# Two layers of cross attention: closing work of a second-layer unit spread over more slots, and another order of loads and stores in the DMA queue

## The edit

Second layer: the pieces that close unit u - 1 are put into other slots of unit u. The first two products of the image softmax get a piece of their own (`image_scores`, piece "fuse", slot 1) with a semaphore of its own; the rest of it follows in slot 2, the shares and the first transposes in slot 3, the second transposes, the transposed weights and the block-diagonal values in slot 4, the product Mb in slot 5, and the two outputs in slots 6 and 7.

In SyncE's queue: the queries of chunk 0 are loaded in slot 3 (before: 5), those of chunk 1 in slot 8 between the keys of chunks 0 and 1 (before: 6), those of chunk 2 stay in slot 9. The result stores of the first layer are issued in slot 9 of the unit that closes it (before: 4 and 5). The shift rows stay in their slot (7 in the first layer, 8 in the second), so that the key stores of slot 5 stand right ahead of them.

```diff
--- before.py
+++ after.py
@@ -106,15 +106,23 @@
             out += [("op", u - 1, j - 4)]
     if u > B:
         if j == 1:
+            out += [("fuse", u - 1)]
+        if j == 2:
             out += [("soft", u - 1)]
-        if j == 2:
-            out += [("shares", u - 1), ("ot", u - 1, 0)]
         if j == 3:
-            out += [("ot", u - 1, 1), ("wt", u - 1), ("bd", u - 1)]
+            out += [("shares", u - 1)]
+        if j == 3:
+            out += [("ot", u - 1, 0)]
         if j == 4:
+            out += [("ot", u - 1, 1)]
+        if j == 4:
+            out += [("wt", u - 1)]
+        if j == 4:
+            out += [("bd", u - 1)]
+        if j == 5:
             out += [("mb", u - 1)]
-        if j in (5, 6):
-            out += [("op", u - 1, j - 5)]
+        if j in (6, 7):
+            out += [("op", u - 1, (6, 7).index(j))]
     if u < 0 and j == 8:
         out += [("shift", 0)]
     if (u, j) == (1, 3):
@@ -254,8 +262,8 @@
         ac_x, ac_c, ac_exp, ac_ph, ac_bg, ac_vs, ac_sr, ac_ot, ac_wt, ac_ex, ac_mb, ac_w, ac_set, ac_ip = (
             sem(f"ac_{n}") for n in ("x", "c", "exp", "ph", "bg", "vs", "sr", "ot", "wt", "ex", "mb", "w", "set", "ip"))
 
-        dv_q, dv_mx, dv_bg, dv_fix, dv_y, dv_nb, dv_o, dv_n2, dv_st, dv_sr, dv_ot, dv_op, dv_bd, dv_f, dv_wt, dv_set, dv_ip, dv_vg = (
-            sem(f"dv_{n}") for n in ("q", "mx", "bg", "fix", "y", "nb", "o", "n2", "st", "sr", "ot", "op", "bd", "f", "wt", "set", "ip", "vg"))
+        dv_q, dv_mx, dv_bg, dv_fix, dv_y, dv_nb, dv_o, dv_n2, dv_st, dv_sr, dv_ot, dv_op, dv_bd, dv_f, dv_wt, dv_set, dv_ip, dv_vg, dv_t = (
+            sem(f"dv_{n}") for n in ("q", "mx", "bg", "fix", "y", "nb", "o", "n2", "st", "sr", "ot", "op", "bd", "f", "wt", "set", "ip", "vg", "t"))
 
         po_y, po_rn, po_ip, po_set, po_v = (sem(f"po_{n}") for n in ("y", "rn", "ip", "set", "v"))
 
@@ -1021,7 +1029,7 @@
                         settled()
                         tt(n2[:, :, hs], ST[:, :, hs, 5], e2[:, :, hs], ALU.max).then_inc(dv_n2, 1)
 
-            def image_softmax(u):
+            def image_scores(u):
                 b, k = u % B, u - B
                 bc = lambda a: a[:, :, :, None].to_broadcast([128, 2, H, NIP])
                 pairs = lambda a: a[:, :, :, :].rearrange("p c h n -> p (c h) n")
@@ -1029,8 +1037,12 @@
                 dv.wait_ge(po_ip, 1)
                 tt(t1[:, :, :, :], ST[:, :, :, 0:NIP], bc(rn), MUL).then_inc(dv_st, 1)
                 dv.wait_ge(dv_st, k + 1)
-                then(tt(pairs(t1), pairs(t1), invip[:, None, NIP * b:NIP * b + NIP].to_broadcast([128, 2 * H, NIP]), MUL))
-                settled()
+                tt(pairs(t1), pairs(t1), invip[:, None, NIP * b:NIP * b + NIP].to_broadcast([128, 2 * H, NIP]), MUL).then_inc(dv_t, 1)
+
+            def image_softmax(u):
+                k = u - B
+                bc = lambda a: a[:, :, :, None].to_broadcast([128, 2, H, NIP])
+                dv.wait_ge(dv_t, k + 1)
                 tt(t1[:, :, :, :], t1[:, :, :, :], ipS[u % 3][:, :, :, :], ADD).then_inc(dv_f, 1)
                 dv.wait_ge(dv_f, 2 * k + 1)
                 then(nc.vector.tensor_reduce(mx[:, :, :], t1[:, :, :, :], AX, ALU.max))
@@ -1144,6 +1156,8 @@
                             normalize(*a)
                         elif what == "ot":
                             attention_back(*a)
+                        elif what == "fuse":
+                            image_scores(*a)
                         elif what == "soft":
                             image_softmax(*a)
                         elif what == "shares":
@@ -1163,6 +1177,7 @@
             normalize(U - 1, NG - 1)
             for part in range(2):
                 attention_back(U - 1, part)
+            image_scores(U - 1)
             image_softmax(U - 1)
             image_shares(U - 1)
             last_output(U - 1)
@@ -1358,7 +1373,7 @@
                                 store_keys(sp, dma, a[0], part)
                         elif what == "shift":
                             shift_rows(*a)
-                        elif what == "op":
+                        elif what == "op" and u > B:
                             result(*a)
                     if u == 0 and j == 8:
                         sp.wait_ge(lo_w["o0"], 1)
@@ -1386,10 +1401,18 @@
                     if u == B + 1 and j == 3:
                         load_ctx(B + 4)
                     if u + 2 < U:
-                        for m in {5: (0,), 6: (1,), 9: (2,)}.get(j, ()):
-                            load_queries(sp, dma, u + 2, m)
-                        for m in {8: (0, 1), 9: (2,)}.get(j, ()):
-                            load_keys(sp, dma, u + 2, m)
+                        if j == 3:
+                            load_queries(sp, dma, u + 2, 0)
+                        if j == 8:
+                            load_keys(sp, dma, u + 2, 0)
+                            load_queries(sp, dma, u + 2, 1)
+                            load_keys(sp, dma, u + 2, 1)
+                        if j == NP - 1:
+                            load_queries(sp, dma, u + 2, 2)
+                            load_keys(sp, dma, u + 2, 2)
+                    if 1 <= u <= B and j == NP - 1:
+                        for part in range(2):
+                            result(u - 1, part)
                     if u + 2 in (1, B, B + 1) and j == NP - 1:
                         load_ind(u + 2)
             load_residual(U - 1)
```

## The program it belongs to

```python
# first layer
q, k, v = split(x @ Wq.T), split(text @ Wk.T), split(text @ Wv.T)
out = attend(q, k, v) + attend(q, split(ip @ Wk_ip.T), split(ip @ Wv_ip.T))
x = out @ Wo.T + bo + x
# second layer
probs_t = softmax(q @ k_t.T * scale)
text_out = probs_t @ v_t
qsem = l2norm(probs_t @ text_ehs)            # per head, 512 wide
fused = q @ k_ip.T * scale + 0.5 * qsem @ l2norm(ip_ehs).T
ip_out = (softmax(fused) * spatial_mask) @ v_ip
x = (text_out + ip_out) @ W_out + b_out + x
```

## The kernel as it stood

| | before |
|---|---|
| median of three executions | 879.05 us (878.93 to 881.83) |
| profiled execution, its own time | 877.47 us |
| its span | 875.7 us |
| TensorE busy (matmuls) | 800.8 us, 91% |
| TensorE busy (weight loads) | 614.0 us, 70% |
| VectorE busy | 562.1 us, 64% |
| ScalarE busy | 431.6 us, 49% |
| GpSimd busy | 322.0 us, 37% |
| mean granted TensorE clock | 0.951 |
| moved by DMA | 96.96 MB |

### Its profile

How to read it: one execution, slowest core, us unless ns; L and a number is a source line. 1 busy time by engine, 2 the same in 40 slices (tenths; PEclk the granted TensorE clock), 3 DMA queues, 4 the chain that set the end, 5 groups by cost and what they waited for, 6 DMA issues and landing times.

```text
span 875.7 us, 18131 instructions
## 1 busy us (share of the span) xinstructions
PE 800.8 (91%) x6776; PEld 614.0 (70%) x6776; DVE 562.1 (64%) x1569; ACT 431.6 (49%) x922; POOL 322.0 (37%) x251
## 2 busy tenths in 40 slices
PE   5779799899999989999999999999999999989796
PEld 5667587677777767786876767777777777656465
DVE  4446354557465847667668579578496695596554
ACT  5234433545545454546565455465464554555451
POOL 4211102101011030103457365374373573664853
PEclk9688888999999989999999999999999999999899
DMA  8952823574626374654342343243241412301010
GB/s 265 232 163 87 215 85 94 136 198 135 167 88 170 97 188 142 153 146 118 102 111 83 100 93 122 62 97 105 76 126 55 120 46 77 93 2 33 1 31 16
DMA packets 80526, 96.96 MB, mean 111 GB/s; under 512 B 9824, under 2 KB 71224, under 8 KB 80440
## 3 DMA queue, kind: packets, MB, share of 16 engines
q1 hardware_dynamic: 79384, 94.82, 39.9%
q10 hardware_dynamic: 1056, 0.98, 0.4%
HBM read 57.71 MB, written 36.70 MB: 108 GB/s over the span
## 4 chain that ended last, share of the span: by engine, by line
PE 69%; DVE 11%; DMA 6%; SPq 4%; issue 4%; ACT 3%; POOL 1%; ACTq 0%; POOLq 0%; DVEq 0%
PE pB L346 22%; PE pB L467 13%; PE pB L426 5%; PE pB L452 5%; PE pB L549 5%; PE pPV L494 4%; PE pPV L489 4%; PE pPV L499 4%; DMA KP<-k0d 3%; PE pB L508 2%; PE pPV L485 2%; DMA QP<-mlo 2%; SPq L1289 2%; DVE Y L991 2%; DVE m_sb L974 1%
## 5 line engine op out<-in xcount | busy, mean ns | idle before, releaser
L1202 POOL TENSOR_TENSOR Y<-P,PH 128x512 f32<-128x512 f32 x160 | 202.7, 1290 | 224.8 <-ACT P L779 224.7
L991 DVE TENSOR_TENSOR Y<-pB,Y 128x512 f32<-128x512 f32 x160 | 105.9, 686 | 61.1 <-PE pB L467 43.3
L769 ACT ACTIVATE PH<-pB 128x512 fp32r<-128x512 f32 x160 | 86.5, 594 | 62.6 <-PE pB L452 56.0
L976 DVE TENSOR_REDUCE m_sb<-pB 128x2 f32<-128x504 f32 x160 | 107.0, 675 | 8.2 <-PE pB L426 8.2
L779 ACT ACTIVATE P<-pB 128x512 f32<-128x512 f32 x160 | 86.6, 597 | 49.7 <-PE pB L452 48.9
L467 PE MATMUL pB<-PH,wk 128*128 128x512 f32 x350 | 99.1, 420 | 7.3 <-ACT P L779 4.1
L693 ACT ACTIVATE Vs<-pPV 128x512 f32<-128x512 f32 (+1 forms) x80 | 39.3, 491 | 131.1 <-PE pPV L489 93.4
L779 ACT ACTIVATE P<-pB,ln 128x512 f32<-128x512 f32 x160 | 101.4, 694 | 0.0
L452 PE MATMUL pB<-QP,KP 52*128 52x256 f32 x640 | 82.7, 338 | 19.7 <-DMA QP<-mlo 17.0
L1178 POOL TENSOR_TENSOR klo<-xin,khi 128x256 fp32r<-128x256 f32 x18 | 13.1, 747 | 229.0 <-ACT khi L693 229.0
L426 PE MATMUL pB<-KP,QP 48*128 48x256 f32 x640 | 76.0, 317 | 21.0 <-DMA KP<-k0d 11.0
(11 more groups left out here) (165 smaller groups left out, 1545.8 us busy)
## 6 DMA issues: line engine op xcount, KB each, us to landing
QP<-q0d SPq DMA_DIRECT2D x64, 192.0 KB, 3.6
KP<-k0d SPq DMA_DIRECT2D x64, 192.0 KB, 4.2
c_sb<-in_cT SPq DMA_DIRECT2D x16, 512.0 KB, 4.6
q0d<-qhi SPq DMA_DIRECT2D x32, 256.0 KB, 2.5
k0d<-khi SPq DMA_DIRECT2D x30, 256.0 KB, 2.5
q0d<-qlo SPq DMA_DIRECT2D x16, 256.0 KB, 2.7
k0d<-klo SPq DMA_DIRECT2D x15, 256.0 KB, 2.8
QP<-q1d SPq DMA_DIRECT2D x32, 96.0 KB, 4.1
```

Of the source, the lines that this page charges most:

```text
L769: act(PH[:, q % HR, :, S * a:S * a + S], two(bank_of["sc", q, a], 128, 2), ACT.Exp, scale=0.25).then_inc(ac_ph, 1)
L976: nc.vector.tensor_reduce(m_sb[:, :, col], v[:, :, 0:TXT1], AX, ALU.max)
L991: tt(Y[:, p, dst, :], bank_of["gp", q, dst][:, :], Y[:, p, dst, :], MUL).then_inc(dv_y, 1)
L1202: tt(Y[:, p, :, ss], P[:, p, :, ss], PH[:, q % HR, :, ss].bitcast(F32), SUB).then_inc(po_y, 1)
```

## On the chip

Run time went down by 3.4%.

| | before | after |
|---|---|---|
| median of four executions | 879.85 us (878.93 to 881.83) | 849.61 us (847.41 to 854.29) |
| ratio, 95% interval | | 0.966 (0.9616 to 0.9705) |
| profiled execution, its own time | 877.47 us | 847.41 us |
| its span | 875.7 us | 845.6 us |
| TensorE busy | 800.8 us, 91% | 787.9 us, 93% |

The kernel is 3.4% faster. Both traces hold the same 6776 products, yet the busy time of TensorE fell by 12.9 us, beside 17.2 us of idle time: 30.1 us together, all of the span's difference.

What follows compares the result with a forecast made beforehand. TensorE, busy 91% of the span, was taken to bound the kernel. First-layer waits summed to 14.7 us, 11 kept, and the second layer counted 0 net, give or take 3: 868 us, 861 to 876 in 8 of 10.

Steps and rivals of the forecast that it cites:

- the sum: Whole kernel: 14.7 us of first-layer TensorE waits, 11 kept, plus 0 net in the second layer, for 868 us.
- The waits that go: First layer, waits for shift rows, 17.0 us in seven: 1.3 off the first unit's 5.60, 1.41 and 10.0 gone.
- The way there: First layer, DMA queue: the shift rows start 2 to 3.5 us sooner and land sooner by more than that.
- The waits for the keys: First layer, maxima for the keys: about 2 us go of the 4.12 us wait at 105.54.
- The discount: First layer: part of the 14.7 us turns into waits for other engines, so 11 us are kept.
- The clock: TensorE: its clock was named beside its idle time as there to win, with no size given.
- The second layer: Spreading the closing work takes a burst off VectorE (alo waits 3.9 us in five); 0 net, give or take 3.
- The strongest way to the other side: Slot 7's output costs 1.2 us of bank waits in seven units (8.4); keys eat first-layer gain but 4 us: 883 us.
- The other half of that way: First layer: the second chunk's keys, now behind its queries, eat all but 4 us of the gain.
- The result stores: First layer, DMA queue: moved out of the way, as part of the rows starting sooner; no size of their own.

## Looking back

### Why the prediction was wrong

Main cause: the kernel got faster by 30.2 us (879.85 to 849.61, ratio 0.966) mostly because TensorE no longer waits in the first layer for the shift rows of its queries. Those rows had been issued behind 768 KB of query loads; the new order of the DMA queue, run alone, gave 856.32 us against 878.13, ratio 0.9776. Each such wait of 2 us and more had been paid twice, as idle time and as a stretch of low clock behind it. I forecast 868 us (861 to 876), the right direction and a little over a third of the size. The step that failed is the sum: it holds idle time alone, with nothing for the clock, and 0 for the second layer.

**The waits that go: right in size.** I read 1.3 + 1.4 + 10.0 = 12.7 us off the waits for the rows. The trace after has 4.3 us of 17.0 left, 12.7 less. The cause, the queries in front of the rows, held too: with both chunks' queries put back ahead of the rows the kernel took 858.28 us, 8.7 us more than with the whole change. With chunk 1's alone it lost 1.1 us (850.75), within the spread of its runs.

**The way there: partly wrong.** I had the rows start 2 to 3.5 us sooner. They are issued 0.8 us behind the transposes of the maxima now, and were 1.3 to 1.5 us behind them in four of the units 2 to 6 and 3.4 us in the fifth. So in most units they start only 0.5 to 0.7 us sooner, and in one 2.6 us. The rest is the time to land: from the end of their issue to TensorE's start there were 4.4 us with both chunks' queries ahead and at most 3.2 without, although the rows were issued 0.8 us behind the transposes in both kernels.

**The waits for the keys: missed, small.** I took 2 us off one of 4.12 us. It was 3.5 us after. The sum of all waits for keys went from 11.0 to 10.9 us, since one in the start, ahead of the first unit, grew from 6.0 to 6.8 us.

**The discount: too large.** I kept 11 of 14.7 us, since TensorE would meet other producers sooner. In the units of the first layer the waits for rows and keys fell by 13.3 us (21.8 to 8.5) and the idle time by 12.1 us (25.2 to 13.1). So 1.2 us came back as other waits, not 3.7. As a forecast of the first layer's idle time alone, 11 us was nearly right.

**The clock: the missing term, and the largest error.** I named the clock as something to win and gave it no term. The granted clock rose from 0.951 to 0.966, and the same 6776 products took 787.9 instead of 800.8 us: 12.9 us, over two fifths of the gain. Of these, 9.5 us lie in the units of the first layer; the rest, 3.4 us, lies ahead of the first unit and in the last two, and isn't shown to come from the change. In the kernel before, a wait of 2.15 us ended at 237.4 us, the 7 us from 236.0 on had a mean clock of 0.65, and the stretch was 5.3 us longer than after the change. When the whole change was kept but the rows of four units were issued late, waits of 3.5 to 4.6 us each brought 12.4 us of slower products beside 16.0 us of idle time, and the kernel took 879.97 us. The granted clock of the kernel before had shown this: 0.81 and 0.84 between 60 and 160 us, where the waits were thickest.

The Trainium skill, in "TensorE: Matmul & The Clock Gate", section "HAM oscillation — how this bites in real kernels", describes this: a wait for a DMA lets TensorE's clock fall, the next block of products starts slow, and the time lost is the time at the low level times (1 - 1.2/2.4). The trace agrees in kind. In size, my estimate of the loss by this rule, from the spans' mean clock, is (1 - 0.951) x 875.7 = 42.9 us before and (1 - 0.966) x 845.6 = 28.8 us after, 14.1 us apart, where the busy time differs by 12.9 us.

**The second layer: 0 forecast, about 6 measured.** I took the spread of the closing for neutral. Run alone it gave 870.88 us against 878.13, ratio 0.9936 (0.9896 to 0.9976), which is 7.3 us by the medians and 5.6 by the ratio. Units 9 to 13 went from 303.7 to 297.8 us, and their idle time from 14.5 to 8.9 us: the waits of TensorE for the low parts that VectorE makes of the attention output (alo, 3.9 us in five) and of the keys (klo, 2.8 us in five) went, those for the attention weights from ScalarE fell from 5.1 to 3.1 us, and new ones came that VectorE ended, 1.9 us in five behind the output (xres) and 1.7 us in five behind ST, each 0.4 us at the longest. The strongest way to the other side, 1.2 us of bank waits in each unit from the output in slot 7, was therefore there in kind, with 0.4 us. The other half of that way, the keys eating all but 4 us of the first layer's gain, did not come.

**The result stores.** I counted their move as part of the help. Put back into slots 4 and 5 alone they cost nothing (848.22 us). They matter only together with the queries: with both back the kernel took 870.88 us and five units of the first layer 205.5 us, with the queries alone 858.28 and 195.7 us. With both, SyncE's spare 1.2 us ahead of the rows is used up: the rows are issued 1.3 to 3.0 us behind the transposes of the maxima, against 0.8 us with the queries alone.

**What is not settled.** In the start, up to 149 us, the change looks like 6.8 us, but the kernel with the old queue order and the new closing, which does the same work in the same order there, took 145.4 us in its profiled execution against 149.2. Some 3.8 us of that part thus vary between executions. The queue order alone and the closing alone give 2.2% and 0.6% by their ratios, the whole change 3.4%; whether the difference is noise stays open.

### What to carry to other kernels

Small transfers that an engine needs next should be issued ahead of large ones that are needed a unit later; count the issue time of what stands in front as well as its bytes. When TensorE is the bound, give each wait of it that is to go a second term for the clock behind it, read from the windows that follow such waits in the trace. And look at pairs of changes to one queue together: each may be free while the slack lasts, and both together not.

### What the runs showed of the hardware

The cost of the clock was of the order of the wait itself: 12.4 us of slower products for 16.0 us of idle time in the four units whose rows were issued late. It was not the same for all waits: with both chunks' queries put back ahead of the rows, waits near 1.2 us left the granted clock at 1.00 in four units, while before the change the 7 us from 236.0 on, around the end of a wait of 2.15 us, had a mean of 0.65. Nor does the length of a wait decide it: in the kernel after, a wait of 2.35 us for the attention weights, ended at 751.67 us, was followed by 7 us at 1.00. Low clock also came where no long wait stands: the kernel after has 0.97 in the stretch from 484.5 to 545.3 us, which took 60.8 us where its neighbours took 59.2 and 59.3, with the same idle time of 1.8 us.

Four small row loads took at most 3.2 us from the end of their issue to the start of the products that need them with no query loads directly ahead, and 4.4 us with 768 KB of queries ahead of them in the same queue.
